# State-space layer of a decoder: the outputs of two steps summed in four 64x64 tiles of TensorE, with four product buffers

## The chip, the cores and the metric

The kernel runs on one core of one Trainium2 chip. The metric is the device time of one execution in microseconds (us); the kernel is run several times and the median counts. The program is a whole two-layer decoder in one launch, all in float32 apart from a few masks; the change touches its first phase alone, the state-space layer.

## What is computed

The layer works on 64 sequences of 128 time steps with 128 features. In the reference (cut):

```python
u_inner = u @ W_in.T + b_in
x, z = jnp.split(u_inner, 2, axis=-1)                 # 256 channels each
dbc = x @ W_x.T + b_x                                 # rank-8 step, 16 B's, 16 C's
delta = jax.nn.softplus(delta_raw @ W_dt.T + b_dt)
A = -jnp.exp(A_log)
h = h * exp(dt_t[..., None] * A) + x_t * dt_t * Bt    # 256 channels x 16 states, over time
y_t = einsum('bdn,bn->bd', h, Ct)                     # sum over the 16 states
y = (y + x * D) * (z * sigmoid(z))
out = y @ W_out.T + b_out                             # then x + out, and a layer norm
```

After it come attention, MLP, cross attention, another MLP, a channel mix, a gated linear attention, a second cross attention and a mixture of experts. None of them is touched.

## The kernel before, in words

The phase (`ssm_phase`) takes the 64 sequences in 16 groups of four. A group has 8 steps, p = 0 to 7 (`U = 8`). A step handles one half of the channels (`half = p % 2`, 128 channels on the 128 partitions) and four of the sixteen states (`nq = p // 2`), for four sequences and 128 time steps: 128 x 2048 elements. Each step is a chain over the engines:

- TensorE forms the input term of the recurrence in PSUM (`ssm_db`, L352): 16 products with 32 rows each, four at a time in four row tiles. There is one such buffer of four banks, so it may be written only when the scan of the step before has read it (`h_ready`).
- ScalarE makes the decays (`ssm_dA`, L445), into two buffers.
- VectorE scans over time (L496) and writes the states, into two buffers of `XC`.
- GpSimd (POOL) multiplies three quarters of the states by C (L559), VectorE the last quarter (L502). These products go into two buffers, `XC[:, 32:64]`.
- TensorE adds up the states of a sequence: four products of 128 x 512 with the identity matrix, accumulated in the bank `yp[half]` (L366). That is done with a lag of two steps: at step p TensorE issues the `ssm_db` of step p, then the sum of step p - 2. Twice per group (steps 2 and 6) a product with a diagonal matrix adds x * D (`skip`, L361).

Around this run the projections of the next group (`head`) and the end of the previous one, one piece per step. On TensorE: the input projection at step 0 (L310), the B, C and step projection at step 1 (L313, L314), a turn of B and the step size at step 2 (L320, L325), z at step 5 (L331), the turn of `dx` at step 6 (L337), and the output projection of the previous group at step 4 (L376). On VectorE: the gating `yg` at steps 1 and 2 (L509), `delta` at step 3 (L483), the residual `r` at step 5 (L516; the second product of L331 waits for it, since `r` reads the bank which that product writes), and the statistics of the layer norm at step 6 (L117, L121). POOL: diagonals at steps 3 and 4 (L539), `dx` at step 5 (L547), the residual at step 2 (L565), the norm at step 6.

The order of every engine is written out by hand, and each waits for the others by semaphores. The lines that the change touches are the lag and the waits in the tensor block, the wait of ScalarE's `xi` on `y_mm`, the waits of VectorE's L502 and L509 and of POOL's L559, and the weight layout: `w_in`, `b_in` and `w_out`.

## Time and profile before

| | |
|---|---|
| median of 3 runs | 3711.24 us (3711.16 to 3727.55) |
| span of the profiled execution | 3714.9 us |
| its own device time | not listed apart from the three runs; span less median is 3.7 us |
| TensorE matmul busy, share of the span | 3331.5 us, 90% |
| VectorE busy | 2389.2 us, 64% |
| GpSimd busy | 2002.1 us, 54% |
| ScalarE busy | 1972.6 us, 53% |
| mean granted clock of TensorE | 0.940 |

The span runs from the first to the last instruction of one execution. Engines are PE (TensorE matmul), PEld (TensorE weight load), DVE (VectorE), ACT (ScalarE), POOL (GpSimd) and SP. A matmul on float32 leaves two records in the trace, so 512 products by the identity are 1024 records. The granted clock is 1.00 at TensorE's upper level (2.4 GHz) and 0.50 at its lower one (1.2 GHz). The first phase ends at 880 us.

### The profile page before, as it was taken

How to read it: one execution, taken by the hardware profiler on the slowest of the kernel's cores; microseconds unless marked ns; L12 is line 12 of the kernel's file. 1: busy time of each engine (PE TensorE's matmuls, PEld its weight loads, DVE VectorE, ACT ScalarE, POOL GpSimd, SP SyncE). 2: the span in 40 equal slices, each digit the busy share in tenths (PEclk: the TensorE clock that was granted, in tenths of full speed). 3: DMA queues.
4: the chain of work that ended last, by engine and by line, in shares of the span. 5: the costliest groups of instructions: out<-in, count | busy, mean ns of one | idle time of the engine just before them, and what ended most of it. 6: DMA issues, size and time to landing. Idle time of an engine off the chain costs nothing. (4 is left out here: it accounts for less than half of the span.)

```text
span 3714.9 us, 102284 instructions
## 1 busy us (share of the span) xinstructions
PE 3331.5 (90%) x41297; PEld 2126.3 (57%) x41297; DVE 2389.2 (64%) x5654; ACT 1972.6 (53%) x3558; POOL 2002.1 (54%) x1774
## 2 busy tenths in 40 slices
PE   7999999996999999879999999969999799999586
PEld 3554555543555555655666667735555466666475
DVE  5888888885455555675666648667777544444365
ACT  5666666653566665434565544346666354444254
POOL 4777887774777787661111126337777412212265
PEclk8999999998999999998999999979999788888698
DMA  4222222225700000000000000000000000000264
GB/s 145 88 83 85 85 85 90 89 83 167 223 2 2 2 2 2 15 10 6 5 5 5 3 6 1 8 7 2 2 2 2 12 20 22 14 11 10 72 179 118
DMA packets 50282, 164.67 MB, mean 44 GB/s; under 512 B 11823, under 2 KB 23218, under 8 KB 40785
## 3 DMA queue, kind: packets, MB, share of 16 engines
q1 hardware_dynamic: 45520, 150.43, 12.6%
q0 software_dynamic: 4352, 8.47, 0.7%
q8 instruction: 296, 4.85, 0.6%
q14 instruction: 114, 0.93, 0.1%
HBM read 149.89 MB, written 43.65 MB: 52 GB/s over the span
## 5 line engine op out<-in xcount | busy, mean ns | idle before, releaser
L496 DVE TENSOR_TENSOR_SCAN XC<-ssm_dA,ssm_db 128x2048 f32<-128x2048 f32 x128 | 565.5, 4418 | 109.3 <-PE ssm_db L352 96.4
L559 POOL TENSOR_TENSOR XC<-XC,XB 128x1536 f32<-128x1536 f32 x128 | 505.8, 3952 | 179.7 <-DVE XC L496 136.0
L366 PE MATMUL ssm_y<-XC,weights 128*128 128x512 f32 x1024 | 472.5, 604 | 2.5 <-POOL XC L559 2.3
L445 ACT ACTIVATE ssm_dA<-ssm_delta,ssm_nega 128x508 f32<-128x508 f32 x512 | 325.1, 707 | 84.1 <-DVE XC L496 83.5
L1173 POOL TENSOR_TENSOR self_pm<-self_pT,weights 128x512 f32<-128x512 f32 x256 | 322.2, 1302 | 64.8 <-ACT self_pT L911 64.2
L366 PEld LDWEIGHTS ssm_y<-XC,weights 128*128 128x128 f32 x1024 | 187.6, 190 | 215.8 <-issue 204.4
L1179 POOL TENSOR_TENSOR XC<-XC,XB 128x128 f32<-128x128 f32 x128 | 60.0, 470 | 399.3 <-DVE XB L1058 399.3
L1599 DVE TENSOR_REDUCE narrow_nmax<-narrow_scores 128x4 f32<-128x308 f32 x256 | 106.4, 472 | 207.7 <-PE narrow_scores L1372 138.4
L2571 POOL TENSOR_TENSOR XC<-XC,weights 128x512 f32<-128x512 f32 x128 | 161.8, 1285 | 111.0 <-ACT XC L2407 111.0
L1044 DVE TENSOR_REDUCE self_nmax<-self_scores 128x4 f32<-128x512 f32 x256 | 158.5, 682 | 88.6 <-PE self_scores L794 88.6
L352 PEld LDWEIGHTS ssm_db<-XB,ssm_dxT 32*128 32x128 f32 x4096 | 135.0, 188 | 99.3 <-DVE XC L496 65.0
L352 PE MATMUL ssm_db<-XB,ssm_dxT 32*128 32x128 f32 x4096 | 160.7, 286 | 24.8 <-DVE XC L496 23.2
L2579 POOL TENSOR_TENSOR XC<-XC,weights 128x512 f32<-128x512 f32 x128 | 161.3, 1282 | 34.0 <-ACT XC L2416 33.9
L1516 ACT ACTIVATE narrow_pT<-narrow_scores 77x1024 f32<-77x1024 f32 x128 | 123.6, 1015 | 83.3 <-PE narrow_scores L1398 73.6
L1837 PEld LDWEIGHTS mlp_yp<-weights,mlp_h 128*128 128x128 f32 x1024 | 133.2, 192 | 58.1 <-issue 56.4
L911 ACT ACTIVATE self_pT<-self_scores 128x1024 f32<-128x1024 f32 x128 | 123.7, 1018 | 77.3 <-PE self_scores L820 54.8
L911 ACT ACTIVATE cross_pT<-cross_scores 77x1024 f32<-77x1024 f32 x128 | 123.6, 1015 | 73.0 <-PE cross_scores L820 59.6
L126 POOL TENSOR_SCALAR narrow_rstd<-narrow_mv 128x4 f32<-128x4 f32 x16 | 3.7, 231 | 279.1 <-DVE narrow_mv L121 279.1
L1865 ACT ACTIVATE mlp_h<-mlp_hp,mlp_bias 128x512 f32<-128x512 f32 x128 | 88.0, 687 | 107.7 <-PE mlp_hp L1829 107.4
L1044 DVE TENSOR_REDUCE cross_nmax<-cross_scores 128x4 f32<-128x308 f32 x256 | 103.9, 467 | 57.5 <-PE cross_scores L794 57.5
L1829 PE MATMUL mlp_hp<-mlp_zT,weights 128*128 128x512 f32 x256 | 133.3, 607 | 1.5 <-ACT mlp_zT L1859 1.5
L1837 PE MATMUL mlp_yp<-weights,mlp_h 128*128 128x128 f32 x1024 | 134.2, 275 | 0.0
(429 smaller groups left out, 8308.6 us busy)
## 6 DMA issues: line engine op xcount, KB each, us to landing
XB<-c_rows SPq DMA_DIRECT2D x64, 1024.0 KB
sorted<-in_padding SPq DMA_DIRECT2D x1, 33280.0 KB, 114.6
experts_we<-in_w_experts SPq DMA_DIRECT2D x72, 323.0 KB, 3.1
experts_rt<-sorted SPq DMA_DIRECT2D x72, 65.0 KB
ssm_xT<-in_xT SPq DMA_DIRECT2D x16, 256.0 KB
XC<-in_w_experts SPq DMA_DIRECT2D x9, 256.0 KB
weights<-in_w_self SPq DMA_DIRECT2D x1, 1412.0 KB, 7.5
cross_ctx_t<-in_ctx SPq DMA_DIRECT2D x16, 77.0 KB
```

The source lines that it names most:

```text
L352: mm = pe.matmul(of_batch(db, b)[:, :, 32 * c:32 * c + 32], dxT[rows, slot, half, c, :], diag(slot, c)[rows, nq, :].rearrange("p (k t) -> ...
L366: mm = pe.matmul(yp[half][:, :].rearrange("p (b t) -> p b t", b=GROUP), ident, of_state(states(32, at), k), start=(k == 0 and nq == 0 and ...
L445: o = act.activation(dA[:, p % 2, :].rearrange("p (b k t) -> p b k t", b=GROUP, k=4)[:, :, k, 1:T], by_batch(delta[:, slot, half, :])[:, : ...
L496: dve.tensor_tensor_scan(states(0, p).rearrange("p m t -> p (m t)"), dA[:, p % 2, :], db[:, :], 0.0, ALU.mult, ALU.add).then_inc(h_ready, 1)
L559: pool.tensor_tensor(states(32, p).rearrange("p (b k) t -> p b k t", k=4)[:, :, 0:3, :], states(0, p).rearrange("p (b k) t -> p b k t", k= ...
L911: act.activation(pT[0:TK, n % 2, 2 * i:2 * i + 2, :], scores[i][0:TK, :, :], ACT.Exp).then_inc(exp_ready, 2)
L1044: dve.tensor_reduce(nmax[:, r, :], sc[r][:, 0:4 * TK].rearrange("p (h t) -> p h t", h=4), AX.X, ALU.max, negate=True).then_inc(max_ready, 1)
L1173: pool.tensor_tensor(pm[:, n % 2, r, :].rearrange("p (h t) -> p h t", h=4), pT[:, n % 2, r, :].rearrange("p (h t) -> p h t", h=4), bcast(V ...
L1829: pe.matmul(hp[j][:, :], w2[:, j * P:(j + 1) * P], zT[:, g % 2, :]).then_inc(h_mm, 1)
L1837: mm = pe.matmul(yp[g % 2][:, b * C:(b + 1) * C], h[:, g % 2, j, b * T:(b + 1) * T], w3[:, j * C:(j + 1) * C], start=(j == 0), stop=(j == 3))
L2571: pool.tensor_tensor(a1(b, r), a1(b, r), bcast(tri, 1, 4), ALU.mult).then_inc(m1_pool, 1)
L2579: pool.tensor_tensor(a2(b, r), a2(b, r), bcast(tri0, 1, 4), ALU.mult).then_inc(m2_pool, 1)
```

## The change

The sums are made at odd steps only, for the two steps p - 3 and p - 2 at once, in four tiles of 64 x 64: row tile r takes channels 64r to 64r + 63, column tile c takes the step of half c. Each of the 16 products (four states by four tiles) reads 64 partitions and writes 64 partitions, with 512 columns as before. Bank `yp[r]` now holds channels 64r to 64r + 63 of both halves, instead of all channels of one half; the columns of `w_in` and `b_in` for z and the rows of `w_out` are put in this order on the host. There are four product buffers in place of two (`hC2`, 16 KB per partition, is new), since a pair of steps is now read together. The x * D product becomes four 64-row products at step 4. Semaphore `y_mm` counts pairs (`PAIRS`, four per group) in place of steps. Both gatings of a group (L509) now wait for its last pair.

```diff
-    SKIP = ((0, 2), (1, 0))
+    PAIRS = U // 2
...
+        hC2 = ph.sb("hC2", [P, 32, T])
...
+        def weighted(p):
+            tile, at = (XC, 32 + 16 * (p % 2)) if p % 4 < 2 else (hC2, 16 * (p % 2))
+            return tile[:, at:at + 16, :]
+
+        def quarters():
+            for r in range(2):
+                for c in range(2):
+                    yield r, c, slice(64 * r, 64 * r + 64), slice(64 * c, 64 * c + 64)
...
-                    if now := lagged(g, p, 2):
+                    if p % 2 == 1 and (now := lagged(g, p, 2)):
                         u, at, gy = now
-                        nq, half = at // 2, at % 2
+                        nq = at // 2
                         if nq == 0 and needed(gy * YS):
-                            pe.wait_ge(y_step, (gy - 1) * YS + half + 1)
-                        if (half, nq) in SKIP:
-                            pe.matmul(chunked(yp[half][:, :]), skip[:, half, :],
-                                      by_chunk(xi[:, slot if p >= 2 else 1 - slot, half, :]), start=(nq == 0), stop=False)
+                            pe.wait_ge(y_step, gy * YS)
                         pe.wait_ge(hC_dve, u + 1)
                         pe.wait_ge(hC_pool, u + 1)
+                        pe.sem_inc(mark, 1)
                         for k in range(4):
-                            mm = pe.matmul(yp[half][:, :].rearrange("p (b t) -> p b t", b=GROUP), ident,
-                                           of_state(states(32, at), k), start=(k == 0 and nq == 0 and (half, 0) not in SKIP),
-                                           stop=(nq == 3 and k == 3))
+                            for r, c, rows, cols in quarters():
+                                mm = pe.matmul(yp[r][cols, :].rearrange("p (b t) -> p b t", b=GROUP), ident[rows, rows],
+                                               of_state(weighted(at - 1 + c)[rows], k), start=(nq == 0 and k == 0),
+                                               stop=(nq == 3 and k == 3))
                         mm.then_inc(y_mm, 1)
+                    if p == 4 and there(g):
+                        for r, c, rows, cols in quarters():
+                            pe.matmul(chunked(yp[r][cols, :]), skip[rows, c, rows], by_chunk(xi[rows, slot, c, :]),
+                                      start=False, stop=False)
...
-                        if needed((g - 2) * U + 5):
-                            act.wait_ge(y_mm, (g - 2) * U + 5)
+                        if needed((g - 2) * PAIRS + 2):
+                            act.wait_ge(y_mm, (g - 2) * PAIRS + 2)
...
-                        if needed(u - 1):
-                            dve.wait_ge(y_mm, u - 1)
-                        dve.tensor_tensor(of_state(states(32, p), 3), of_state(states(0, p), 3), c_wide(nq, 3), ALU.mult)\
+                        if needed(g * PAIRS + nq - 1):
+                            dve.wait_ge(y_mm, g * PAIRS + nq - 1)
+                        dve.tensor_tensor(of_state(weighted(p), 3), of_state(states(p), 3), c_wide(nq, 3), ALU.mult)\
                             .then_inc(hC_dve, 1)
                     if p in (1, 2) and there(g - 1):
-                        half = p - 1
-                        dve.wait_ge(y_mm, g * U - 1 + half)
+                        r_ = p - 1
+                        dve.wait_ge(y_mm, g * PAIRS)
...
-                        if needed(u - 1):
-                            pool.wait_ge(y_mm, u - 1)
+                        if needed(g * PAIRS + nq - 1):
+                            pool.wait_ge(y_mm, g * PAIRS + nq - 1)
...
-    w.add("w_in", a("W_in").T)
-    w.add("b_in", columns(a("b_in")))
+    w.add("w_in", a("W_in").T[:, gated])
+    w.add("b_in", columns(a("b_in")[gated]))
...
-    w.add("w_out", tiles(a("W_out").T))
+    w.add("w_out", tiles(a("W_out").T[quarters.reshape(-1)]))
```

How TensorE's instructions stand in one group in the loop, steps 0 to 4 of the kernel before. `ssm_db` is the input term, `ssm_y` a sum, `ssm_pj` a projection:

```order
L352 MATMUL ssm_db<-XB,ssm_dxT 128x4x32 x16
L366 MATMUL ssm_y<-XC,weights 128x512 x4
L310 MATMUL ssm_pj<-ssm_xT,weights 128x512 x2
L352 MATMUL ssm_db<-XB,ssm_dxT 128x4x32 x16
L366 MATMUL ssm_y<-XC,weights 128x512 x4
L313 MATMUL ssm_pj<-ssm_xi,weights 80x512
L314 MATMUL ssm_pj<-ssm_xi,weights 80x512
L352 MATMUL ssm_db<-XB,ssm_dxT 128x4x32 x16
L366 MATMUL ssm_y<-XC,weights 128x512 x4
L320 MATMUL ssm_pj<-weights,ssm_dbc 128x16 x4
```

The same place after the change, steps 0 to 2 (its lines are numbered 14 higher; the sum is L379):

```order
L366 MATMUL ssm_db<-XB,ssm_dxT 128x4x32 x16
L324 MATMUL ssm_pj<-ssm_xT,weights 128x512 x2
L366 MATMUL ssm_db<-XB,ssm_dxT 128x4x32 x16
L379 MATMUL ssm_y<-ssm_hC,weights 64x512 x16
L327 MATMUL ssm_pj<-ssm_xi,weights 80x512
L328 MATMUL ssm_pj<-ssm_xi,weights 80x512
L366 MATMUL ssm_db<-XB,ssm_dxT 128x4x32 x16
L334 MATMUL ssm_pj<-weights,ssm_dbc 128x16 x4
L339 MATMUL ssm_pj<-ssm_dbc,weights 128x512
```

The sums at steps 0 and 2 are gone; the one at step 1 has 16 products. Steps 5 to 7 after the change:

```order
L366 MATMUL ssm_db<-XB,ssm_dxT 128x4x32 x16
L379 MATMUL ssm_y<-ssm_hC,weights 64x512 x16
L345 MATMUL ssm_pj<-ssm_xT,weights 128x512 x2
L366 MATMUL ssm_db<-XB,ssm_dxT 128x4x32 x16
L351 MATMUL ssm_pj<-weights,ssm_dx 128x128 x8
L366 MATMUL ssm_db<-XB,ssm_dxT 128x4x32 x16
L379 MATMUL ssm_y<-XC,weights 64x512 x16
```

At step 6 the x * D product and the sum that stood between the two `ssm_db` are gone, and only the turn of `dx` is left.

## Rows read from the trace of the kernel before

**Rows 1.** The page: busy time of each engine.
```profile
PE 3331.5 (90%) x41297; PEld 2126.3 (57%) x41297; DVE 2389.2 (64%) x5654; ACT 1972.6 (53%) x3558; POOL 2002.1 (54%) x1774
```

**Rows 2.** Windows, steady part of the first phase (columns in its first line).
```profile
core 0: us, PE busy (x) PEld busy (x) DVE busy (x) ACT busy (x) POOL busy (x), PEclk, DMA share, GB/s
60.00:860.00 800.00, 758.27 (x5668) 398.54 (x5668) 693.00 (x429) 491.35 (x764) 631.25 (x287) 1.00 0.24 85
```

**Rows 3.** Groups of instructions: busy, mean ns of one, idle before, releaser.
```profile
L366 PE MATMUL ssm_y<-XC,weights 128*128 128x512 f32 x1024 | 472.5, 604 | 2.5 <-POOL XC L559 2.3 <-DVE ssm_yg L509 0.2
```

**Rows 4.** Timeline, one group, VectorE (start us, us, engine line operation; idle before).
```profile
399.14 4.42 DVE L496 TENSOR_TENSOR_SCAN XC<-ssm_dA,ssm_db 128x2048 f32<-128x2048 f32 x1 [0.65 <-PE ssm_db L352]
...
405.50 4.42 DVE L496 TENSOR_TENSOR_SCAN XC<-ssm_dA,ssm_db 128x2048 f32<-128x2048 f32 x1 [1.05 <-PE ssm_db L352]
...
411.95 4.42 DVE L496 TENSOR_TENSOR_SCAN XC<-ssm_dA,ssm_db 128x2048 f32<-128x2048 f32 x1 [0.70 <-PE ssm_db L352]
...
418.40 4.42 DVE L496 TENSOR_TENSOR_SCAN XC<-ssm_dA,ssm_db 128x2048 f32<-128x2048 f32 x1 [0.70 <-PE ssm_db L352]
...
423.57 1.22 DVE L483 SCALAR_TENSOR_TENSOR ssm_delta<-ssm_pj,ssm_spl 128x1024 f32<-128x1024 f32 x1
424.70 4.41 DVE L496 TENSOR_TENSOR_SCAN XC<-ssm_dA,ssm_db 128x2048 f32<-128x2048 f32 x1
...
430.64 4.42 DVE L496 TENSOR_TENSOR_SCAN XC<-ssm_dA,ssm_db 128x2048 f32<-128x2048 f32 x1 [0.64 <-PE ssm_db L352]
...
435.81 0.68 DVE L516 TENSOR_TENSOR ssm_r<-ssm_pj,ssm_xr 128x512 f32<-128x512 f32 x1
438.84 4.42 DVE L496 TENSOR_TENSOR_SCAN XC<-ssm_dA,ssm_db 128x2048 f32<-128x2048 f32 x1 [2.35 <-PE ssm_db L352]
...
445.02 0.38 DVE L121 BATCH_NORM_AGGREGATE ssm_mv<-ssm_stats 128x2 f32<-128x6 f32 x4 [0.16 <-DVE ssm_stats L117]
445.32 4.41 DVE L496 TENSOR_TENSOR_SCAN XC<-ssm_dA,ssm_db 128x2048 f32<-128x2048 f32 x1
...
451.20 4.42 DVE L496 TENSOR_TENSOR_SCAN XC<-ssm_dA,ssm_db 128x2048 f32<-128x2048 f32 x1 [0.74 <-PE ssm_db L352]
```

**Rows 5.** Timeline, the last group, VectorE: no next group's projections beside it.
```profile
815.35 4.42 DVE L496 TENSOR_TENSOR_SCAN XC<-ssm_dA,ssm_db 128x2048 f32<-128x2048 f32 x1 [0.65 <-PE ssm_db L352]
...
821.06 4.42 DVE L496 TENSOR_TENSOR_SCAN XC<-ssm_dA,ssm_db 128x2048 f32<-128x2048 f32 x1 [0.57 <-PE ssm_db L352]
```

**Rows 6.** Timeline, the same group as rows 4, TensorE, steps 0 to 2.
```profile
402.45 1.88 PE L310 MATMUL ssm_pj<-ssm_xT,weights 128*128 128x512 f32 x4
404.26 1.17 PE L352 MATMUL ssm_db<-XB,ssm_dxT 32*128 32x128 f32 x32
405.37 3.70 PE L366 MATMUL ssm_y<-XC,weights 128*128 128x512 f32 x8
408.90 1.02 PE L313 MATMUL ssm_pj<-ssm_xi,weights 128*80 128x512 f32 x2
```

**Rows 7.** Timeline, the same group, POOL, step 5.
```profile
439.14 2.50 POOL L547 TENSOR_TENSOR ssm_dx<-ssm_delta,ssm_xi 128x512 f32<-128x512 f32 x2
```

**Rows 8.** Timeline, TensorE in the self attention: four column tiles, then next shape.
```profile
1201.15 1.06 PE L830 MATMUL self_sums<-self_pT,self_ones 128*32 128x512 f32 x8
1202.34 1.17 PE L794 MATMUL self_scores<-self_kT,self_qT 32*128 32x128 f32 x32
```

**Rows 9.** Timeline, TensorE in the cross attention: two row tiles of 64.
```profile
1716.82 1.09 PE L776 MATMUL cross_proj<-weights,cross_cT 64*77 64x512 f32 x4
```

**Rows 10.** Timeline, TensorE in the first group, step 2.
```profile
46.47 2.00 PE L352 MATMUL ssm_db<-XB,ssm_dxT 32*128 32x128 f32 x32 [2.67 <-DVE XC L496]
48.40 4.49 PE L366 MATMUL ssm_y<-XC,weights 128*128 128x512 f32 x8
```

**Rows 11.** Windows, granted clock of rows 10.
```profile
46.00:50.00 4.00, 3.54 (x34) 2.54 (x35) 2.58 (x3) 2.55 (x4) 3.51 (x1) 0.58 0.00 0
```

**Rows 12.** Timeline, TensorE, the last sum of the phase.
```profile
865.57 5.37 PE L366 MATMUL ssm_y<-XC,weights 128*128 128x512 f32 x8 [2.32 <-POOL XC L559]
```

**Rows 13.** Windows, the stretch of rows 12.
```profile
865.80:869.20 3.40, 3.40 (x5) 1.34 (x5) 0.00 (x0) 0.00 (x0) 0.87 (x1) 0.50 0.02 5
```

More of the change, by code:

```diff
@@ L218, in c_wide, with states @@
             return XB[:, 32 + 16 * (q % 2) + 4 * k:32 + 16 * (q % 2) + 4 * k + 4, :]
-        def states(first, p):
-            return XC[:, first + 16 * (p % 2):first + 16 * (p % 2) + 16, :]
+        def states(p):
+            return XC[:, 16 * (p % 2):16 * (p % 2) + 16, :]
+        def weighted(p):
[5 more added lines that the diff above has]
+                    yield r, c, slice(64 * r, 64 * r + 64), slice(64 * c, 64 * c + 64)
         def of_batch(tile, b):
@@ L495, in step @@
                             dve.wait_ge(hC_pool, u - 1)
-                        dve.tensor_tensor_scan(states(0, p).rearrange("p m t -> p (m t)"), dA[:, p % 2, :], db[:, :], 0.0,
+                        dve.tensor_tensor_scan(states(p).rearrange("p m t -> p (m t)"), dA[:, p % 2, :], db[:, :], 0.0,
                                                ALU.mult, ALU.add).then_inc(h_ready, 1)
@@ L499, in step @@
                         c_there(dve, g, nq)
-                        if needed(u - 1):
-                            dve.wait_ge(y_mm, u - 1)
-                        dve.tensor_tensor(of_state(states(32, p), 3), of_state(states(0, p), 3), c_wide(nq, 3), ALU.mult)\
+                        if needed(g * PAIRS + nq - 1):
+                            dve.wait_ge(y_mm, g * PAIRS + nq - 1)
+                        dve.tensor_tensor(of_state(weighted(p), 3), of_state(states(p), 3), c_wide(nq, 3), ALU.mult)\
                             .then_inc(hC_dve, 1)
                     if p in (1, 2) and there(g - 1):
-                        half = p - 1
-                        dve.wait_ge(y_mm, g * U - 1 + half)
+                        r_ = p - 1
+                        dve.wait_ge(y_mm, g * PAIRS)
                         if needed(g - 1):
                             dve.wait_ge(out_mm, g - 1)
-                        dve.tensor_tensor(yg[:, half, :], yp[half][:, :], zs[:, 1 - slot, half, :], ALU.mult)\
+                        dve.tensor_tensor(yg[:, r_, :], yp[r_][:, :], zs[:, 1 - slot, r_, :], ALU.mult)\
                             .then_inc(y_step, 1)
@@ L556, in step @@
                         c_there(pool, g, nq)
[L557 to L558 removed]
+                        if needed(g * PAIRS + nq - 1):
+                            pool.wait_ge(y_mm, g * PAIRS + nq - 1)
                         pool.tensor_tensor(
[L560 to L561 removed]
+                            weighted(p).rearrange("p (b k) t -> p b k t", k=4)[:, :, 0:3, :],
+                            states(p).rearrange("p (b k) t -> p b k t", k=4)[:, :, 0:3, :],
                             XB[:, 32 + 16 * (nq % 2):48 + 16 * (nq % 2), :].rearrange("p (k b) t -> p b k t", k=4)[:, :, 0:3, :],
@@ L2928, in lay_out_weights @@
     w.add("ident", ident)
-    w.add("w_in", a("W_in").T)
-    w.add("b_in", columns(a("b_in")))
+    quarters = at.reshape(2, 1, 64) + P * np.arange(2)[None, :, None]
+    gated = np.concatenate([np.arange(2 * P), 2 * P + quarters.reshape(-1)])
+    w.add("w_in", a("W_in").T[:, gated])
+    w.add("b_in", columns(a("b_in")[gated]))
     R = a("W_dt").shape[1]
```

2 lines of the change are left out of this document (removed).

## The prediction

> **What bounds the kernel now.** I read the page first: TensorE is busy for 90% of the span, more than any other engine [rows 1], and in the steady part of the first phase for 758 of 800 us, at the upper clock level throughout [rows 2]. The sums that the change halves take 472.5 us of it [rows 3]. That invites the conclusion that half of them, 236 us, comes off. The timeline says otherwise. One group of eight steps goes from the scan at 399.14 to the one at 451.20, 52.06 us, and its eight intervals are 6.36, 6.45, 6.45, 6.30, 5.94, 8.20, 6.48 and 5.88 us [rows 4]. The loop that no step can beat is: scan, then `ssm_db` of the next step (one buffer, free only after the scan), then the next scan. Where nothing else stands in the way this takes 5.71 us [rows 5]: 4.42 of scan and 1.29 of `ssm_db` with its hand-overs. So the whole phase can win no more than 52.06 less 8 x 5.71 = 6.4 us per group, and only where TensorE is what makes an interval longer.
>
> **What a pair costs.** At the upper level `ssm_db` holds TensorE for 1.11 us and four full products for 3.53 (start to start) [rows 6]. The trace has no 64x64 tiles. Its nearest rows are two row tiles of 64, whose two products of 512 columns take 1.09 us [rows 9], and four column tiles of 32, whose four take 1.06 [rows 8]; one full product alone takes 1.02 [rows 6]. So a set in tiles costs what one product costs, and 16 products in four tiles cost four: 3.53 us for two steps, where now it is 3.53 for one. If the tiles ran in two sets it would be 7.1, and one after the other 14.1; no row points there.
>
> After four column tiles the next shape of tile starts at 1202.34, while their last record ends at 1202.21: 0.13 us in which TensorE runs nothing [rows 8]. I charge 0.13 to each pair, 3.66 in all. The Trainium skill ("TensorEngine Tiling (Array Packing)", Tiling Modes) says that a change of tiling mode drains the engine; the trace agrees, and without this charge the sum below would be some 2 us lower.
>
> **The eight intervals at the upper level**, first those that TensorE sets:
> - Step 0: now `ssm_db`, sum, L310 (402.45 to 404.26, 1.81 [rows 6]). The sum is gone, 1.11 + 1.81 is far below 5.71: 6.36 becomes 5.71, **-0.65**.
> - Step 1: `ssm_db`, pair, and a projection that holds TensorE for the rest of today's 6.45, 1.81: 6.45 becomes 6.58, **+0.13**. This is the one place where the pair is on the path, and it saves nothing there.
> - Step 2: the sum goes. Left are small products that wait for ScalarE. VectorE has two operations of 128x512 behind the scan, each 0.68 like `r` [rows 4], and cannot start the next scan before 4.42 + 1.36, about 5.8: **-0.65**.
> - Step 4: x * D (one set, about 0.9) and the output projection in place of sum and projection: 5.94 becomes 5.71, **-0.23**.
> - Step 7: pair alone, 1.11 + 3.66 = 4.77, under the loop: 5.88 becomes 5.75, **-0.13**.
>
> Then those that VectorE sets, which stay. Step 3: `delta` ends at 424.79 and the next scan starts at 424.70 [rows 4]. Step 5: `r` ends at 436.49, only then may the second half of L331 go, then `ssm_db`, then the scan [rows 4]; 8.20 stays, and the 2.35 us of idle time that VectorE shows there are not TensorE's load. Step 6: the statistics end at 445.40 and the scan starts at 445.32 [rows 4]; the removed sum and x * D end at the same time by chance, so their 4.5 us bring nothing.
>
> Sum: -0.65 + 0.13 - 0.65 - 0.23 - 0.13 = -1.53 us per group, of 6.4 possible. The four product buffers cost nothing: POOL now waits for a pair issued a step earlier, and was never the bound (631 of 800 us busy [rows 2]). Host layout, `PAIRS` and the later gating cost nothing inside the loop; the gating stands behind the pair at step 1, which ends about 3.7 us after the scan's start, while VectorE comes to it after scan and product, 4.42 + 0.68 = 5.1.
>
> **What goes the other way: the clock.** The sums also filled TensorE. Without them it idles at even steps. Step 0: 5.71 - 1.11 - 1.81 = 2.8 us before the next `ssm_db`. Step 2: products with 9 and 16 rows, in pieces. Step 6: nothing until POOL has `dx`, which now ends 2.80 us after the scan's start [rows 4, 7], then a turn of 1 us, then another wait. The trace has this situation twice. In the first group, where no sums exist yet, TensorE did `ssm_db` and one projection and then waited 2.67 us; the granted clock over the next 4 us was 0.58, `ssm_db` took 2.00 us in place of 1.17, and the sum behind it 4.49 in place of 3.70 [rows 6, 10, 11]. At the phase's end it waited 2.32 us, the clock was 0.50 through most of what followed, and the sum took 5.37 [rows 6, 12, 13]. Everywhere between, where the sums filled the gaps, it was 1.00 [rows 2]. So I expect a fall after the idle stretches of steps 0, 2 and 6 of every group. The Trainium skill ("TensorE: Matmul & The Clock Gate", HAM oscillation) describes kernels that pay such a fall at each burst; the trace agrees.
>
> Price of a fall: `ssm_db` +0.83 [rows 6, 10], the pair behind it +0.79 or +1.67 [rows 6, 10, 12]; I take the middle, +1.23, for the falls will come at all phases of the burst.
> - In step 0 both count, for step 1 has no slack: 0.83 + 1.23 = **+2.06**.
> - In step 2 only `ssm_db` counts, less the 0.08 by which VectorE was late anyway: **+0.75**. The pair at step 3 has 6.30 - 4.77 = 1.53 us of slack.
> - In step 6 the interval has 6.48 - 5.71 = 0.77 of slack, and the pair at step 7 has 5.71 - 4.77 = 0.94. `ssm_db`, a slower turn of `dx` and the pair exceed it a little: **+0.3**, my estimate between 0 and 1.
>
> 3.11 - 1.53 = +1.58 us per group. For 15 groups' worth (first and last have part of either side) **+23.7 us**. At the end of the phase the last pair waits longer for POOL, both gatings come after it (+0.7) and it runs wholly at the lower level: **+1.5**. Sum +25 us. Against the profiled execution that is a span of 3714.9 + 25 = 3740; its span lies 3.7 us above the median, and for the median it gives 3711.2 + 25 = **3736 us**.
>
> **Bounds of the clock's price**: below, no falls, 0; above, the lower level through the whole pair and projection of step 1 (+0.83 + 3.53 + 0.9), 6.3 us per group in all, which gives +70 us, 3781. A measurement tells 0.5% (18.6 us) from no change; 3736 is just beyond it.
>
> **The rivals.**
> 1. *The clock holds* (faster). The scan loop is then all there is: 15 x -1.53 + 1.5 = -21, **3690 us**. It decides if idle stretches of 2 to 3 us between dense bursts are not enough. For: at step 5 TensorE waits for `r` today as well, for a shorter time, and the clock holds. Against: the two falls above, one of them after the same work as step 0 will have. Chance 0.13.
> 2. *Falls, but fewer or better hidden* (no change). If the lower level meets only every second burst, or lies in the idle time, the price is about 1.5 us per group and cancels the gain: -5 to +18, about **3715**. The falls in steps 2 and 6 can hide behind VectorE. Chance 0.31.
> 3. *My forecast*, +18 to +55: 0.44.
> 4. *The lower level stays on*, so that pair and projection of step 1 run at half rate and the next gap finds it still low: +55 or more, **3775**. Chance 0.08.
> 5. *The tiles do not run four at a time*. Two sets: step 1 takes 10.0, step 3 8.2, step 5 10, step 7 8.2: about +8 us per group, **3830**. Rows 8 and 9 speak against it, each with its own kind of tile. Chance 0.04.
>
> **The numbers.** Slower by over 0.5%: 0.56; within 0.5%: 0.31; faster: 0.13. The range leaves out rival 1's centre and the far ends of 4 and 5: 3698 to 3768 us.
>
> **What would show it.** In the profile after: TensorE's busy time of the sums near halved, yet the interval of step 1 at 6.6 or more and steps 3, 5, 6 at 6.3, 8.2, 6.5; sets of four records that start within a few ns; granted clock below 1.00 in the phase, with `ssm_db` taking up to 2.0 us at odd steps. If the phase's windows show 1.00, rival 1 holds and I am wrong on the sign. If the pair takes over 4 us at the upper level, rival 5. If the clock falls and the group still takes under 52 us, the slacks at steps 3 and 7 are larger than I read.

## The result, and the profile after

The changed kernel takes 3747.3 us (median of 17 runs, 3728.17 to 3762.93), the kernel before, on the same chip, 3722.2 us (17 runs, 3705.75 to 3759.12). The ratio is 1.0055 with a 95% interval of 1.0033 to 1.0076: **slower**, by 25.1 us between the medians and by 12 to 28 us by the interval. Single runs of one kernel lie up to 1.4% apart, so below I read what an edit did first from the trace (how long a group of eight steps takes) and only then from the times.

From the page of the changed kernel, the lines on the engines and on the instruction queue:

```profile
PE 3221.7 (86%) x42385; PEld 2051.7 (55%) x42385; DVE 2392.9 (64%) x5654; ACT 1968.1 (53%) x3558; POOL 2007.4 (54%) x1774
...
q8 instruction: 352, 5.77, 0.6%
```

TensorE works 110 us less than in [rows 1], and the time is still longer. The window of [rows 2] now, the same columns:

```profile
60.00:860.00 800.00, 623.17 (x6508) 308.85 (x6506) 675.25 (x411) 480.32 (x754) 620.51 (x282) 0.87 0.23 85
```

TensorE: 623 us busy in place of 758, at a granted clock of 0.87 in place of 1.00. VectorE does 18 us less work in the same window, which is to say that the phase runs slower. The groups of instructions of the phase, to set beside [rows 3] (busy us, mean ns of one, idle before and its releasers):

```profile
L379 PE MATMUL ssm_y<-ssm_hC,weights 64*64 64x512 f32 x1024 | 148.2, 728 | 3.6 <-POOL ssm_hC L576 3.6
...
L379 PE MATMUL ssm_y<-XC,weights 64*64 64x512 f32 x1024 | 144.9, 713 | 0.0
...
L513 DVE TENSOR_TENSOR_SCAN XC<-ssm_dA,ssm_db 128x2048 f32<-128x2048 f32 x128 | 565.6, 4419 | 126.5 <-PE ssm_db L366 116.0 <-ACT ssm_dA L462 10.3
```

The sums hold TensorE for 148.2 + 144.9 = 293.1 us in place of 472.5, though part of that is at half clock. The scan is what it was, but waits 116 us for `ssm_db` (96 before).

One group of steps, TensorE, from step 0 to the head of step 2, beside [rows 6] (start us, us, engine line operation; idle before):

```profile
246.38 1.17 PE L366 MATMUL ssm_db<-XB,ssm_dxT 32*128 32x128 f32 x32 [0.22 <-DVE XC L513]
247.48 1.98 PE L324 MATMUL ssm_pj<-ssm_xT,weights 128*128 128x512 f32 x4
...
252.17 1.17 PE L366 MATMUL ssm_db<-XB,ssm_dxT 32*128 32x128 f32 x32 [2.71 <-DVE XC L513]
253.28 5.36 PE L379 MATMUL ssm_y<-ssm_hC,weights 64*64 64x512 f32 x32
258.57 1.08 PE L327 MATMUL ssm_pj<-ssm_xi,weights 128*80 128x512 f32 x2
```

And the windows over the idle stretch with `ssm_db`, and over the pair behind it:

```profile
250.00:253.40 3.40, 1.23 (x36) 1.11 (x40) 2.81 (x2) 2.71 (x6) 1.39 (x2) 1.00 0.62 202
253.40:257.00 3.60, 3.60 (x20) 1.15 (x24) 3.59 (x1) 1.30 (x3) 2.94 (x1) 0.53 0.24 100
```

TensorE waits 2.71 us for the scan, the granted clock just behind is 0.53, so nearly all of that stretch is at the lower of the two levels (0.50, 1.2 GHz), and a pair takes 5.36 us. At the upper level a pair takes 3.66, as a row of a later kernel shows below.

All groups at once. I took the starts of the scans in the timeline and averaged their intervals over groups 2 to 13 (us), and counted the places between 60 and 870 us where the records of the granted clock go to the lower level, with the time spent there:

```
           step 0    1    2    3    4    5    6    7 | group | falls, us at the lower level
before       6.37 6.45 6.45 6.30 5.94 8.20 6.49 5.83 | 52.03 |  1,   3
after        5.95 7.29 6.55 6.20 5.85 8.33 6.69 6.39 | 53.26 | 51, 215
```

The last scan of the phase starts at 878.70 in place of 857.03 us (+21.7), and the next phase's first DMA at 903.46 in place of 881.09: **+22.4 us for the phase**, where all of the edit lies. The two profiled spans differ by 31.9 us (3746.8 and 3714.9); the other 9.5 us lie in the rest of the program, where the two kernels are the same. From the last scan on it took 2843 to 2871 us in the profiled executions of all kernels here.

Not every fall comes in every group. Of the 51, 15 start in step 2 and 15 in step 6, one in each of groups 1 to 15; 7 start in step 0 and 3 in step 1; 11 in steps 4 and 5. One place more is slow, the last step of every second group. Groups 2, 4, 6 and so on have a step 7 of 6.3 to 7.3 us, the odd ones one of 5.88. TensorE there:

```profile
186.99 4.51 PE L379 MATMUL ssm_y<-XC,weights 64*64 64x512 f32 x32
193.08 1.17 PE L366 MATMUL ssm_db<-XB,ssm_dxT 32*128 32x128 f32 x32 [1.58 <-issue]
194.19 1.98 PE L324 MATMUL ssm_pj<-ssm_xT,weights 128*128 128x512 f32 x4
198.89 2.05 PE L366 MATMUL ssm_db<-XB,ssm_dxT 32*128 32x128 f32 x32 [2.72 <-DVE XC L513]
```

It stands for 1.58 us, and "issue" says that the profile shows nothing that it waited for. The program loop takes two groups per pass and jumps back at this place, so I read it as TensorE waiting for its next instructions; `unrolled` below tests that. The last row shows the other effect once more, `ssm_db` at the lower level from its first product (2.05 us, as in [rows 10]).

### The profile page after: what moved, and what is told of

It reads as the page before. It is cut to its first block and busy times, and to the rows that moved or that the text cites. A ratio compares the mean times of both kernels' runs of the same rounds, so it can differ in the third digit from the quotient of the medians.

```text
span 3746.8 us, 104383 instructions
## 1 busy us (share of the span) xinstructions
PE 3221.7 (86%) x42385; PEld 2051.7 (55%) x42385; DVE 2392.9 (64%) x5654; ACT 1968.1 (53%) x3558; POOL 2007.4 (54%) x1774
## 3 DMA queue, kind: packets, MB, share of 16 engines
q1 hardware_dynamic: 45520, 150.43, 12.3%
q0 software_dynamic: 4352, 8.47, 0.6%
q8 instruction: 352, 5.77, 0.6%
## 5 line engine op out<-in xcount | busy, mean ns | idle before, releaser
L576 POOL TENSOR_TENSOR ssm_hC<-XC,XB 128x1536 f32<-128x1536 f32 x64 | 259.1, 4049 | 113.5 <-DVE XC L513 112.4
L576 POOL TENSOR_TENSOR XC<-XC,XB 128x1536 f32<-128x1536 f32 x64 | 252.5, 3946 | 82.4 <-DVE XC L513 82.3
L366 PE MATMUL ssm_db<-XB,ssm_dxT 32*128 32x128 f32 x4096 | 185.8, 327 | 108.5 <-DVE XC L513 100.2
L366 PEld LDWEIGHTS ssm_db<-XB,ssm_dxT 32*128 32x128 f32 x4096 | 157.0, 224 | 195.2 <-DVE XC L513 152.3
L379 PE MATMUL ssm_y<-ssm_hC,weights 64*64 64x512 f32 x1024 | 148.2, 728 | 3.6 <-POOL ssm_hC L576 3.6
L379 PE MATMUL ssm_y<-XC,weights 64*64 64x512 f32 x1024 | 144.9, 713 | 0.0
```

The source lines that it names most:

```text
L366: mm = pe.matmul(of_batch(db, b)[:, :, 32 * c:32 * c + 32], dxT[rows, slot, half, c, :], diag(slot, c)[rows, nq, :].rearrange("p (k t) -> ...
L379: mm = pe.matmul(yp[r][cols, :].rearrange("p (b t) -> p b t", b=GROUP), ident[rows, rows], of_state(weighted(at - 1 + c)[rows], k), start= ...
L576: pool.tensor_tensor(weighted(p).rearrange("p (b k) t -> p b k t", k=4)[:, :, 0:3, :], states(p).rearrange("p (b k) t -> p b k t", k=4)[:, ...
```

## The experiments

The theories: **clock** (the lower level behind idle stretches gives back what the pairs save), **jump** (a stall at the loop's jump back, which came with the pairs) and **tiles** (pairs that do not run four at a time, or drain at the mode changes). Twelve kernels ran. Their table first, in the columns of the one above; ratios are against the kernel before on the same chip, with their 95% intervals.

```
             step 0     1    2    3    4    5    6    7 | group | falls, us | ratio
before_half    5.98  8.21 5.84 7.92 5.85 8.86 6.63 6.05 | 55.33 | 59, 229 | 1.0137 [1.0114, 1.016]
untiled        5.72 11.58 7.05 9.31 5.72 9.88 6.54 9.05 | 64.85 | 37, 167 | 3912.32 us, one run
fill_0         5.72  6.57 6.52 6.20 5.81 8.38 6.62 6.04 | 51.86 | 39, 164 | 1.0026 [1.0009, 1.0042]
fill_all       6.36  6.57 6.51 6.20 5.90 8.34 6.47 7.12 | 53.48 | 19,  92 | 1.0072 [1.0043, 1.01]
unrolled       5.72  7.27 6.76 6.20 5.86 8.22 6.72 5.81 | 52.54 | 51, 225 | 1.0017 [0.999, 1.0045]
long_before    6.38  6.47 6.47 6.32 5.94 8.21 6.51 5.83 | 52.13 |  0,   0 | 1.0008 [0.9984, 1.0031]
split_u        6.46  6.57 6.43 6.60 6.42 9.78 6.39 5.94 | 54.60 | 41, 191 | 1.0099 [1.0072, 1.0127]
split_all_u    6.68  5.72 6.26 6.19 6.98 9.72 6.37 6.68 | 54.59 | 44, 198 | 1.0094 [1.0068, 1.012]
best1          5.96  6.57 5.72 6.33 5.71 8.30 6.39 5.77 | 50.74 | 12,  75 | 0.9966 [0.9948, 0.9983]
best2          5.72  5.72 6.26 6.19 5.71 8.30 6.37 5.76 | 50.02 |  6,  48 | 0.9927 [0.9902, 0.9951]
best2_loop     6.48  5.72 6.26 6.19 5.71 8.48 6.47 5.83 | 51.14 |  9,  44 | 0.9971 [0.9954, 0.9988]
before_u       6.46  6.45 6.45 6.30 5.94 8.10 6.50 5.79 | 51.98 |  0,   0 | 0.9971 [0.9953, 0.999]
```

### before_half: the kernel before, with nearly half of the sums left out

```diff
-    SKIP = ((0, 2), (1, 0))
+    SKIP = ((0, 0), (1, 0))
...
-                        for k in range(4):
+                        wide = T if half else 1
+                        for k in range(4 if half else 1):
```

The product's columns are cut to `wide` as well, and the x * D product of that half moves from step 6 to step 2. Half of the channels then lack their sums in the output.

> The kernel before, with tiles and pairs of the change nowhere in it; the sums of the even steps are left out but for four columns (and x * D of that half moves from step 6 to step 2), so half of the channels lack their state sums in the output. It takes 12 us of TensorE work per group away and adds nothing. Theory A: the clock falls as in the changed kernel, step 1 still has its full sum behind a possible fall, and the group takes 52 to 54 us: no faster than the kernel before, up to 25 us slower. Theory B: without pairs there is nothing to pay, the group falls to 50.5 and the kernel gains 20 to 25 us.

3752.5 us against 3701.42, ratio 1.0137: a kernel in which work is only taken away, with no tile, no buffer and no gating changed, is slower than the kernel before. Its window, and TensorE at the same place in a group as above:

```profile
60.00:820.00 760.00, 610.29 (x4713) 331.94 (x4712) 615.47 (x378) 443.57 (x695) 564.65 (x259) 0.86 0.22 82
```

```profile
256.76 1.96 PE L310 MATMUL ssm_pj<-ssm_xT,weights 128*128 128x512 f32 x4
261.21 1.21 PE L352 MATMUL ssm_db<-XB,ssm_dxT 32*128 32x128 f32 x32 [2.48 <-DVE XC L497]
262.35 5.31 PE L367 MATMUL ssm_y<-XC,weights 128*128 128x512 f32 x8
```

A similar idle stretch (2.48 us), the same full products as in [rows 6], 5.31 us in place of 3.70. This shows the clock theory's mechanism without the tiles, the pairs, the buffers and the later gating: here the idle time that less work leaves costs more than the work. The size was a miss: 55.33 us per group where 52 to 54 were expected, and 51 us slower where at most 25 were. It loses more per group than the changed kernel, above all at step 3 (7.92 against 6.20); why there I did not follow.

### fill_0 and fill_all: products that nobody reads in the idle stretches

```diff
+            def filler(n):
+                for _ in range(n):
+                    pe.matmul(pj[0][:, :], ident, w_in[:, 0:4 * P])
...
+                        if j == 0:
+                            filler(2)
```

fill_0 has this alone, two products ahead of L324 at step 0. fill_all has three more behind the transposes of step 2 and three at step 6 ahead of the wait for `dx`.

> The changed kernel with the two extra products at step 0 only. Theory A: the falls between step 0 and step 1 go, step 1 takes 6.6 us in nearly every group in place of 7.29 on average, step 0 5.72 in place of 5.95; the falls of steps 2 and 6 stay, so step 2 stays at 6.5 and step 7 at 6.4 on average. The group falls by 0.7 to 1.2 us, the kernel gains 10 to 18 us over the changed one and is within 0.3% of the kernel before. Theory B: nothing gained, or 1 us per group lost.

> The changed kernel with eight extra products of 128x512 per group that nobody reads, written into a free projection bank: two at step 0 before the input projection, three at step 2 behind the turn of B, three at step 6 while TensorE waits for dx. They add some 7 us of TensorE work per group, all of it in its idle stretches. Theory A (the clock's falls in these stretches ate the gain): the granted clock is 1.00 from 60 us to the phase's last sum, a group takes 50.7 to 51.2 us (53.3 now, 52.03 before), the kernel is 35 to 45 us faster than the changed one, and 15 to 22 us faster than the kernel before (ratio about 0.995). Theory B (the time went into the pairs themselves, their waits or the hand-over between tile shapes, and the clock is a side effect): the group stays at 53 us or more, since TensorE only has more to do.

Windows of fill_0, then of fill_all:

```profile
60.00:820.00 760.00, 605.43 (x6408) 302.68 (x6408) 658.13 (x403) 476.32 (x741) 606.69 (x278) 0.90 0.24 88
```

```profile
60.00:820.00 760.00, 645.64 (x6473) 319.55 (x6476) 640.15 (x390) 465.25 (x725) 590.09 (x267) 0.95 0.24 85
```

fill_0 does what the clock theory says: steps 0 and 1 are 5.72 and 6.57 in every group, where the changed kernel has 5.95 and 7.29, and the group is 1.40 us shorter (0.95 of it here, most of the rest at step 7, where its stall is shorter, 6.04 against 6.39). The time is 3710.01 us, ratio 1.0026 against the changed kernel's 1.0055. The last scan starts at 856.50 us, where the kernel before has 857.03: in the profiled executions the phase itself is as fast as before.

fill_all was a miss. The clock is higher again (0.95, 19 falls) and the group is longer, 53.48 us. The steps say where. Step 2 takes 6.51 us in every group without any fall, while best1 below, with two products there in place of three, takes 5.72: the third costs more than it saves. And step 7 of the even groups takes 7.4 to 9.6 us. TensorE there, in fill_all:

```profile
197.66 1.04 PE L374 MATMUL ssm_db<-XB,ssm_dxT 32*128 32x128 f32 x25 [1.69 <-DVE XC L521]
200.13 0.81 PE L374 MATMUL ssm_db<-XB,ssm_dxT 32*128 32x128 f32 x7 [1.43 <-issue]
```

TensorE runs dry in the middle of `ssm_db`, after 25 of its 32 records. So the jump's stall is an effect of its own, apart from the clock, and it hides most of the gain; the groups that show neither a stall nor a fall take 51.51 us, still over the 50.7 to 51.2 expected.

### unrolled: the changed kernel with the loop over groups written out

```diff
-            with eng.Fori(1, NG - 2, 2) as g:
+            for g in range(1, NG - 1, 2):
```

The same on SyncE's queue.

> The changed kernel with the loop over the groups of this phase written out for all engines (no jump back); nothing else differs. The trace of the changed kernel shows a stall of TensorE inside step 7 of every second group, where the loop jumps back, that the kernel before has not: step 7 takes 6.3 to 7.3 us there and 5.88 in the other groups, and blocks of instructions of 16 KB are fetched eight times per loop pass, where the kernel before fetched none once it was in the loop. Theory F (the 68 extra products per pass no longer fit and are fetched anew at each pass): step 7 is 5.8 to 5.9 us in all groups, a group takes 52.5 to 52.8 us in place of 53.3, and the kernel gains 5 to 10 us over the changed one. The falls of the clock stay, 45 to 55 of them. Theory A alone (step 7 is late because the pair runs at the lower clock level): step 7 stays at 6.4 on average.

TensorE at the same place as above:

```profile
186.89 4.66 PE L379 MATMUL ssm_y<-XC,weights 64*64 64x512 f32 x32
191.59 1.17 PE L366 MATMUL ssm_db<-XB,ssm_dxT 32*128 32x128 f32 x32
192.70 1.98 PE L324 MATMUL ssm_pj<-ssm_xT,weights 128*128 128x512 f32 x4
```

No stall. Step 7 is 5.76 to 5.89 in all groups, and the group is 52.54, 0.72 us less. The falls are 51 as before, so they do not come from the loop, though fewer start in steps 0 and 1 (6, in place of 10). The last scan starts at 865.15 us, 13.6 earlier than in the changed kernel and 8.1 later than in the kernel before. The ratio, 1.0017 [0.999, 1.0045], agrees with that but would not prove it by itself; the step does.

### long_before: is it the number of instructions?

The instruction queue (q8 above) fetched 5.77 MB in 352 packets, 16 KB each. Between 100 and 800 us it fetches 5 in the kernel before and 58 in the changed one, whose pass through the loop has 68 products more. If the length of the pass makes the fetches and the fetches make the stall, a longer pass of the kernel before must stall too. Each product of the sums is cut in two of 256 columns, 62 products more per pass:

```diff
+                            first = k == 0 and nq == 0 and (half, 0) not in SKIP
+                            for bs in ((slice(0, 4),) if first else (slice(0, 2), slice(2, 4))):
```

> The kernel before with nearly every product of a sum cut into two of 256 columns: 62 more products per pass of the loop, as many as the change adds within 6, with the same columns, no tiles, no pairs and no idle stretch. Theory F: blocks of instructions are fetched at each pass, step 7 of every second group is 0.5 to 1.5 us longer, the clock stays at 1.00 and the kernel is 4 to 10 us slower than before. If the fetch is harmless: within 0.1% of the kernel before, apart from some 0.03 us per cut product on the path of steps 0 to 2.

Its queue and its window:

```profile
q8 instruction: 352, 5.77, 0.6%
```

```profile
60.00:820.00 760.00, 722.03 (x6266) 550.19 (x6268) 654.76 (x403) 475.13 (x740) 601.01 (x278) 1.00 0.24 88
```

The fetches came, 59 of them, as many as in the changed kernel. The stall did not: step 7 is 5.83 and the group 52.13. So the length of the pass brings the fetches, but the fetches alone cost nothing here. The traces bear out that the jump matters: idle times of TensorE of over 1 us that end by "issue" occur between 60 and 870 us in the changed kernel, fill_all and best2_loop alone, at the jump or in the step behind it, and in none of the six kernels without the loop, which fetch 39 to 50 blocks too. Why the fetches cost time in the changed kernel and not in long_before is **not settled**. It could be what TensorE has left to do when the jump comes (before, each product of the burst ahead of it is a full one), but no run tells that apart.

### untiled: the pairs without the tiles

```diff
-                            for r, c, rows, cols in quarters():
-                                mm = pe.matmul(yp[r][cols, :].rearrange("p (b t) -> p b t", b=GROUP), ident[rows, rows],
-                                               of_state(weighted(at - 1 + c)[rows], k), start=(nq == 0 and k == 0),
+                            for c in range(2):
+                                mm = pe.matmul(yp[c][:, :].rearrange("p (b t) -> p b t", b=GROUP), ident,
+                                               of_state(weighted(at - 1 + c), k), start=(nq == 0 and k == 0),
```

The products x * D are full too, and the host's layout of the weights is that of the kernel before. Four buffers, pairs at odd steps and the later gating stay.

> The changed kernel with its pairs as eight full products by the 128x128 identity (and x * D as two full ones) in place of 64x64 tiles. If a set of four tiles costs what one full product costs, a pair here takes 7.1 us in place of 3.6, and the odd steps are bound by TensorE: 10.0, 8.2, 10.0 and 8.2 us for steps 1, 3, 5 and 7, a group of 58 to 60 us, 80 to 120 us more than the changed kernel. If the tiles do not run together, this kernel is as fast as the changed one.

3912.32 us (one run), group 64.85. Part of a step 1 of this kernel:

```profile
247.97 2.50 PE L366 MATMUL ssm_db<-XB,ssm_dxT 32*128 32x128 f32 x32
250.40 8.28 PE L379 MATMUL ssm_y<-XC,weights 128*128 128x512 f32 x16
```

A pair in full products takes 8.28 us here, partly at the lower level, and stretches steps 1, 3, 5 and 7. The group is 5 to 7 us over the 58 to 60 expected, which reckoned with the upper level. So the pairing alone costs 11.6 us per group over the changed kernel, and the tiles win it back. They do run four at a time, and that part of the tiles theory is out; what the mode changes cost is read under point 2 below.

### split_u and split_all_u: half a pair in each step

If idle stretches are the trouble, the pair's 16 sets could be spread: two of its four k at the odd step, two at the next even one. split_u does it for the first three pairs, split_all_u for all four, with both gatings at step 2. Both are unrolled and have fillers at step 2 alone (three and one).

```diff
+                    lag = 2 if p % 2 == 1 else 3
...
+                        ks = range(4) if nq == 3 else (0, 1) if lag == 2 else (2, 3)
```

> A version meant to beat both, written out without a loop: tiles as in the change, but the pairs of steps 0 to 5 are summed in two parts of two states each, at steps 3 and 4, 5 and 6, 7 and 0, so that an even step has 1.8 us of sums in its idle stretch; the last pair stays whole at step 1; at step 2 three products that nobody reads stand in the gap. Theory A and F together: no fetch stall, few falls (under 10 from 60 us on), group 50.9 to 51.3 us, 12 to 18 us faster than the kernel before. If falls remain at step 4 or 6, 52 us and no gain.

> As the previous version, but the last pair is split too (steps 1 and 2), both gatings move to step 2, and one product that nobody reads is left at step 2. TensorE no longer sets step 1 (1.11 + 1.8 + 1.81 us of work): 5.72 in place of 6.57. VectorE sets step 2: scan, product and two gatings, 4.42 + 3 x 0.69, 6.5. Group 50.5 to 51.0 us if the clock holds, 16 to 22 us faster than the kernel before; the gap of step 2 is the weak place, with a fall there step 3 takes up to 7 us.

Both failed: ratios 1.0099 and 1.0094, groups 54.6 in place of 50.9 to 51.3 and 50.5 to 51.0. TensorE at step 5 of split_all_u:

```profile
449.21 1.95 PE L385 MATMUL ssm_y<-ssm_hC,weights 64*64 64x512 f32 x16
451.09 1.12 PE L354 MATMUL ssm_pj<-ssm_xT,weights 128*128 128x512 f32 x2
455.15 2.00 PE L354 MATMUL ssm_pj<-ssm_xT,weights 128*128 128x512 f32 x2 [2.94 <-DVE ssm_r L552]
457.08 1.91 PE L375 MATMUL ssm_db<-XB,ssm_dxT 32*128 32x128 f32 x32
```

At step 5 TensorE waits for `r` whatever it does. With half a pair ahead of that wait the wait is 2.94 us long, and what stands behind it runs at the lower level (2.00 in place of 1.12, 1.91 in place of 1.17), all on the path to the next scan: step 5 takes 9.7 us. Half the work was moved to the wrong side of a wait. The good part is step 1 of split_all_u: 5.72 us, the bare loop.

### best1, best2, best2_loop: what the findings give together

best1 is the changed kernel unrolled, with fillers at steps 0 (two products), 2 (two), 4 (one) and 6 (three). best2 keeps the fillers at steps 0, 4 and 6 and splits the last pair alone, over steps 1 and 2, with both gatings at step 2 and one filler there; the pairs at steps 3, 5 and 7 stay whole. best2_loop is best2 with the loop.

```diff
+                        if p % 2 == 1:
...
+                            sums((0, 1) if nq == 3 else range(4), nq != 3)
+                        elif there(g) and more(g):
+                            pending.append(lambda: sums((2, 3), True))
```

> The changed kernel without its loop, with products that nobody reads in all four gaps: two at step 0, two at step 2, one at step 4 before the output projection, three at step 6. Pairs, tiles and waits are the change's own. If falls of the clock and the stall at the jump back are all that stood between the change and its gain, no or hardly any fall is left from 60 us on, the group is 50.9 to 51.6 us (5.72, 6.57, 6.05 to 6.5, 6.20, 5.70, 8.47, 6.47, 5.85), and the kernel is 7 to 16 us faster than the kernel before and 25 to 35 us faster than the changed one. If something else costs time, the group stays over 52.

> As the previous one, but the last pair of a group alone is split over steps 1 and 2, with both gatings at step 2 and one unread product there. The pairs of steps 3, 5 and 7 stay whole, since a half pair at step 5 left TensorE idle before the residual and the clock fell (steps 5 of 9.7 us in the two split kernels). Step 1 goes from 6.57 to 5.72, step 2 is 6.26, the group 50.3 to 50.7 us, the kernel 18 to 25 us faster than the kernel before. If the clock falls at step 2, step 3 takes 6.6 or more and the gain is half.

> The previous kernel with the loop left in. It has the most instructions of all in one pass. If the stall at the jump back is a matter of the number of instructions, step 7 of every second group takes 7 us or more and the clock falls in the stall: 10 to 25 us slower than the same kernel written out. If not, equal within 2 us.

best2's window, and three rows of its TensorE, a half pair, a whole one in step 3, and step 5's:

```profile
60.00:820.00 760.00, 639.29 (x6810) 315.32 (x6806) 679.41 (x414) 491.45 (x761) 625.75 (x283) 0.99 0.24 90
```

```profile
406.43 1.95 PE L388 MATMUL ssm_y<-ssm_hC,weights 64*64 64x512 f32 x16
...
410.75 3.66 PE L388 MATMUL ssm_y<-XC,weights 64*64 64x512 f32 x32 [0.43 <-DVE ssm_yg L550]
...
422.28 3.66 PE L388 MATMUL ssm_y<-ssm_hC,weights 64*64 64x512 f32 x32
```

The clock holds (0.99), the pair takes 3.66 us, and the group 50.02. The last scan starts at 835.66 us, 21.4 before that of the kernel before. The time is **3692.33 us, ratio 0.9927 [0.9902, 0.9951]: faster than both kernels.** best1 gives 3708.43 and 0.9966, its step 1 still carrying the whole pair (6.57); its last scan starts at 845.73. With the loop back (best2_loop) the group is 51.14, and 0.76 of the 1.12 us lie in step 0, where the stall of the jump now falls (7.27, 8.84, 8.81 and 6.41 in four of the passes). That is 18.5 us slower than best2 by the medians, as its expectation had it for a stall, but at step 0 and not at step 7.

### before_u: the control

The kernel before with the loop written out, as in `unrolled`.

> The kernel before without its loop, a control: it had no stall at the jump, so its group stays at 52.0 us and its time is that of the kernel before within the uncertainty. If it gains 5 us or more, writing the loop out is worth something by itself and the gain of the changed kernel without its loop says nothing on the change.

Its group is 51.98 against 52.03, and there was no stall to take away; yet its ratio is 0.9971 [0.9953, 0.999]. About 0.3% of a ratio can thus come without the phase moving, from a part of the program that I did not trace to a cause. By their times alone best1 (0.9966) and best2_loop (0.9971) are therefore not told from this control, and only their groups (50.74 and 51.14) say that the phase is shorter. best2 is told from it: its slowest run (3698.05 us) is below the fastest of the control (3702.38), on the same chip. Of best2's 0.73% I count the 21.4 us (0.57%) that the scans show, and of `unrolled`'s gain the 0.72 us per group.

## Why the prediction was right

The forecast was 3736 us and +25 us, slower with a chance of 0.56; measured are +25.1 us between the medians, +22.4 for the phase in the trace. The absolute time, 3747.3, is 11 above it because the kernel before ran 11 us above its first median too. The sign holds, and so does the mechanism: idle stretches lose the clock, and that costs more than the pairs save. That the size agrees so well is partly luck, for the terms do not all hold, and two errors stand against each other: too much for the falls at steps 0 and 1, nothing for the loop's jump. Per group, the forecast beside the intervals (the floor of a step is its interval in groups without a fall or a stall; step 2 has a fall in every group of the changed kernel, so its floor is that of best1):

```
                                    forecast   measured
step 0, floor                        -0.65      -0.65   (5.72)
step 1, floor                        +0.13      +0.12   (6.57)
step 2, floor                        -0.65      -0.73   (5.72, best1)
step 3                                0         -0.10
steps 4 and 5                        -0.23      +0.03
step 6                                0         -0.02
step 7, floor                        -0.13      +0.05
sum of the floors                    -1.53      -1.30
falls, steps 0 and 1                 +2.06      +0.95
falls, step 2                        +0.75      +0.83
falls, step 6                        +0.3       +0.22
stall of the jump, step 7             0         +0.51
sum                                  +1.58      +1.23   (rounded, 53.26 - 52.03)
```

1. **The ceiling.** That the phase can win at most 6.4 us per group, and only where TensorE makes an interval longer, was the reading that mattered. Sums that cost 472.5 us [rows 3] fell to 293 and the floors won 1.3 us per group. Rival 1's 3690 us was, by these floors, about 3 us too low. The -0.13 of step 7 did not come: its floor is 5.88 us, and in the kernel before the odd groups take 5.87 and the even ones 5.79. The x * D products of the kernel before stand behind the `ssm_db` of steps 3 and 6, not 2 and 6; the sum above does not rest on it.
2. **The pair.** 3.53 + 0.13 = 3.66 us were forecast, reckoned from start to start. The pair's row is 3.66 us long, but from start to start it holds TensorE for 3.59 (146.93 to 150.52 in the rows of the last section) and the projections behind it for 1.88 in place of 1.81. Together that is the 5.47 us of the forecast, so what the mode changes cost on this path is 0.13 us, though not all in the pair. That no row of 64x64 tiles existed did not matter, since the two nearest [rows 8, 9] agreed. Rival 5 is out by this row, and `untiled` shows what its world looks like.
3. **The falls.** The clock falls behind idle stretches, as [rows 10 to 13] had it, at steps 0/1, 2 and 6. `before_half` shows it for a burst of full products, and `fill_0` for steps 0 and 1. My price of one at steps 0 and 1 was somewhat high and their number too: steps 0 and 1 together take 12.3 us without a fall and 13.8 to 14.0 with one, 1.5 to 1.7 against the 2.06 I charged, and it fell in 10 of 15 groups, not in every one. A 2.7 us wait brings the fall sometimes; two cases in the trace could not show the share. The Trainium skill ("TensorE: Matmul & The Clock Gate", HAM oscillation) tells of kernels that pay at each burst; these runs agree for the idle stretches of steps 2 and 6 and only in part for step 0.
4. **Steps 4 and 5.** This term failed: -0.23 forecast, +0.03 measured. The gain came and went again. Step 4 reaches 5.70 as forecast, and step 5, which I had put down as unchanged, becomes 8.47 in place of 8.20. Rows of fill_all, whose clock is undisturbed there:

```profile
450.84 2.07 POOL L564 TENSOR_TENSOR XB<-ssm_Bt,weights 128x512 f32<-128x512 f32 x2
...
452.41 1.06 DVE L527 TENSOR_TENSOR XC<-XC,XB 128x512 f32<-128x512 f32 x1
...
453.39 0.68 DVE L541 TENSOR_TENSOR ssm_r<-ssm_pj,ssm_xr 128x512 f32<-128x512 f32 x1
454.12 1.13 PE L352 MATMUL ssm_pj<-ssm_xT,weights 128*128 128x512 f32 x2 [1.59 <-DVE ssm_r L541]
```

The earlier scan brings VectorE's product into the time in which POOL writes its diagonals (450.84 to 452.91); it takes 1.06 us, not 0.80 as at this step of the kernel before or 0.69 as elsewhere, `r` comes that much later, and everything behind `r` with it. In a group of fill_0 whose step 4 took 6.11 us, the diagonals end at 588.22, 0.1 us into the product, and step 5 takes 8.10:

```profile
586.12 2.10 POOL L562 TENSOR_TENSOR XB<-ssm_Bt,weights 128x512 f32<-128x512 f32 x2
588.11 0.69 DVE L525 TENSOR_TENSOR XC<-XC,XB 128x512 f32<-128x512 f32 x1
...
588.72 0.68 DVE L539 TENSOR_TENSOR ssm_r<-ssm_pj,ssm_xr 128x512 f32<-128x512 f32 x1
```

So it goes in groups 1 to 14 of the changed kernel, of fill_0, unrolled and the kernel before, within 0.03 us: where the diagonals end 0.2 to 0.5 us into the product, it ends 0.55 us after them, and step 5 takes 8.10 us plus what the product takes beyond 0.69. The groups of one kernel run the same instructions here and differ in when the scan starts and in the clock, and the relation holds with a fall and without, which shows the overlap as the cause.
5. **The stall.** Not in the forecast: I costed the 68 further products per pass at their time on TensorE and nothing at the loop's jump. At step 7 it is +0.51 us per group, 6 us over the six jumps between groups 2 and 13, and it stands in for the falls of which I had too many. With the loop written out in both kernels the last scan starts at 865.15 us (unrolled) against 857.16 (before_u): without the jump the phase loses 8 us and not 22, part of it because fewer falls then start in steps 0 and 1. That is rival 2's case and not mine, and the time of unrolled, ratio 1.0017, is within 0.5% of the kernel before. The 0.5% was passed only with a cost that I had not seen.
6. **The end of the phase.** +1.5 forecast; from the last scan to the next phase it is 24.8 us in place of 24.1, so +0.7. The last pair of the changed kernel, beside [rows 12], and the gatings behind it:

```profile
887.33 5.36 PE L379 MATMUL ssm_y<-ssm_hC,weights 64*64 64x512 f32 x32 [3.59 <-POOL ssm_hC L576]
```

```profile
892.75 1.29 DVE L526 TENSOR_TENSOR ssm_yg<-ssm_y,ssm_zs 128x512 f32<-128x512 f32 x2 [8.91 <-PE ssm_y L379]
```

It starts after a longer wait and runs at the lower level, but takes the 5.37 us of the single sum before, tile drain or not; the second gating adds 0.6.

## What to carry to other kernels

Before halving an engine's work, find the loop that it does not belong to and price each step of it by which engine is last there: here 179 us of TensorE's work were worth about 20 us (1.30 x 15). Then ask what the engine will do in the time set free. Idle stretches of 2 to 3 us between bursts can leave the burst behind them at half the clock (a pair of 5.36 us in place of 3.66), and a few products that nobody reads, with one burst cut so that it straddles a short wait and not a long one and the loop written out, turned a loss of 0.6% into a gain of 0.7%, of which the phase itself accounts for 0.57%. And count the instructions of a long loop: look at its last step in odd and even passes apart, since a mean over the group hides a stall at the jump.

## What the runs showed of the hardware that I had not expected

- The clock can be lost by removing work alone: before_half runs at 0.86 in the window where the kernel before has 1.00, and is 1.4% slower.
- The same idle stretch loses it in one group and not in another. Step 1 of the changed kernel two groups before the one shown above, the wait the same 2.71 us, the pair at full speed (3.66 us and not 5.36):

```profile
145.83 1.17 PE L366 MATMUL ssm_db<-XB,ssm_dxT 32*128 32x128 f32 x32 [2.71 <-DVE XC L513]
146.93 3.66 PE L379 MATMUL ssm_y<-ssm_hC,weights 64*64 64x512 f32 x32
150.52 1.09 PE L327 MATMUL ssm_pj<-ssm_xi,weights 128*80 128x512 f32 x2
...
152.40 1.17 PE L366 MATMUL ssm_db<-XB,ssm_dxT 32*128 32x128 f32 x32
```

- The jump back of a loop can leave TensorE without work for 1.4 to 1.6 us in the rows shown here (at most 2.9, in another pass of fill_all), makes step 7 up to 3.8 us longer with what follows from it (9.64 against 5.87 in fill_all), and not at all in long_before, which fetches as many instruction blocks (59 against 58). What decides is open.
- Four 64x64 tiles took the time of one full product: a pair's 16 tiled products 3.66 us, half a pair 1.95, beside 3.70 for four full ones [rows 6].
- A VectorE product of 128x512 took 0.69 us alone, and up to 1.06 where it started beside a POOL product of the same size: it then ended 0.55 us after POOL's did, whatever the overlap between 0.2 and 0.5 us.
